# One transfer of 512 KB in place of two of 256 KB for the first batch's x

### What is the reference?

```python
x = L0_attn_x
x = x + 0.5 * ffn(layernorm(x), w_gate, w_up, w_down)
x = x + attention(layernorm(x), wq, wk, wv)     # rotary q and k, softmax over 512 keys
x = x + 0.5 * ffn(layernorm(x), w_gate, w_up, w_down)

def ffn(x, w_gate, w_up, w_down):               # integer weights times 1/127
    return (silu(x @ wg.T) * (x @ wu.T)) @ wd.T
```

### Which lines change?

The two transfers of half a batch (128 rows of 2 KB each) become one of the whole batch (128 rows of 4 KB), with one semaphore for both halves. Batch 1 still comes in two halves.

```diff
-        x_loaded = [[sem(f"x{b}{h}_loaded") for h in range(2)] for b in range(BATCHES)]
+        x_whole_loaded = sem("x0_loaded")
+        x_loaded = [[x_whole_loaded] * 2, [sem(f"x1{h}_loaded") for h in range(2)]]
...
+            def load_first_x():
+                sp.dma_start(resid[:, 0], x[0].rearrange("(p t) d -> p t d", t=TILES)).then_inc(x_whole_loaded, 16)
+
             def load_x(b, half):
...
             def load_all():
-                load_x(0, 0)
-                load_x(0, 1)
+                load_first_x()
                 load_gate_up(0)
                 load_gate_up(1)
                 load_x(1, 0)
```

More of the change, by code:

```diff
@@ L389, in program @@
                     sp.dma_start(down_int, w_down).then_inc(down_loaded, 16)
-                    for b in range(BATCHES):
-                        load_x(b, 0)
-                        load_x(b, 1)
+                    load_first_x()
+                    load_x(1, 0)
+                    load_x(1, 1)
                 for b, (start, stop) in STORES:
```

### What did one profiled run look like?

How to read it: one execution, slowest core, us unless ns; L and a number is a source line. 1 busy time by engine, 2 the same in 40 slices (tenths; PEclk the granted TensorE clock), 3 DMA queues, 4 the chain that set the end, 5 groups by cost and what they waited for, 6 DMA issues and landing times.

```text
span 133.1 us, 2224 instructions; the slowest of 8 cores (131.6 to 133.1 us)
## 1 busy us (share of the span) xinstructions
PE 124.1 (93%) x800; PEld 111.5 (84%) x800; DVE 88.4 (66%) x227; ACT 72.9 (55%) x144; POOL 64.4 (48%) x75
## 2 busy tenths in 40 slices
PE   5979997999999999999997989999999999999970
PEld 5969876998888899779787878888899999999970
DVE  0657796684575967988896886986869277454320
ACT  4055997929999235054551186378166273967300
POOL 2222199049699859715326339156049002487500
PEclk9999999999999999999999999999999999999999
DMA  4799970000000000000000000000000001200022
GB/s 152 140 241 382 317 226 5 0 2 2 0 0 5 0 0 0 0 5 0 0 0 0 0 2 0 5 0 0 0 0 0 5 0 73 85 5 0 0 79 79
DMA packets 3033, 6.02 MB, mean 45 GB/s; under 512 B 592, under 2 KB 720, under 8 KB 3024
## 3 DMA queue, kind: packets, MB, share of 16 engines
q1 hardware_dynamic: 3024, 5.90, 14.3%
HBM read 4.85 MB, written 1.05 MB: 44 GB/s over the span
## 4 chain that ended last, share of the span: by engine, by line


## 5 line engine op out<-in xcount | busy, mean ns | idle before, releaser
L443 POOL TENSOR_TENSOR hid_lo<-hid,hid_hi 128x512 fp32r<-128x512 f32 (+1 forms) x28 | 29.1, 1057 | 21.7 <-ACT hid_hi L533 21.5
L666 DVE TENSOR_TENSOR hid<-gated,up_ps 128x512 f32<-128x512 f32 (+1 forms) x30 | 17.4, 579 | 12.9 <-PE up_ps L759 6.2
L431 POOL TENSOR_TENSOR rstd<-var_eps,minus_half 128x2 f32<-128x2 f32 x12 | 9.3, 777 | 30.7 <-DVE var_eps L626 30.7
L759 PE MATMUL gate_ps<-xt_hi,gate_up_hi 128*128 128x256 f32 (+1 forms) x64 | 17.1, 348 | 0.9 <-ACT gate_up_hi L483 0.9
L533 ACT ACTIVATE hid_hi<-hid 128x512 fp32r<-128x512 f32 (+1 forms) x30 | 15.9, 545 | 3.1 <-DVE hid L666 3.0
L524 ACT ACTIVATE gated<-gate_ps 128x512 f32<-128x512 f32 (+1 forms) x24 | 11.8, 492 | 9.3 <-PE gate_ps L759 8.6
L759 PE MATMUL gate_ps<-xt_lo,gate_up_hi 128*128 128x256 f32 (+1 forms) x64 | 16.5, 339 | 0.1
L759 PE MATMUL up_ps<-xt_lo,gate_up_hi 128*128 128x256 f32 (+1 forms) x64 | 16.3, 336 | 0.0
L759 PE MATMUL up_ps<-xt_hi,gate_up_hi 128*128 128x256 f32 (+1 forms) x64 | 16.3, 336 | 0.0
L759 PEld LDWEIGHTS gate_ps<-xt_lo,gate_up_hi 128*128 128x128 f32 x64 | 11.0, 189 | 1.6 <-DVE xt_lo L649 0.3
L620 DVE BATCH_NORM_STATS2 bn<-resid 128x6 f32<-128x256 f32 x24 | 9.0, 417 | 4.8 <-DMA resid<-x 4.6
(11 more groups left out here) (133 smaller groups left out, 337.6 us busy)
## 6 DMA issues: line engine op xcount, KB each, us to landing
gate_up_int<-gate_up SPq DMA_DIRECT2D x6, 256.0 KB, 7.7
resid<-x SPq DMA_DIRECT2D x4, 256.0 KB, 5.3
turned_qk<-down SPq DMA_DIRECT2D x1, 768.0 KB, 9.5
cross<-qkv SPq DMA_DIRECT2D x2, 256.0 KB, 9.4
rope_sb<-rope SPq DMA_DIRECT2D x1, 512.0 KB, 8.9
out<-resid SPq DMA_DIRECT2D x1, 512.0 KB, 2.9
out<-resid SPq DMA_DIRECT2D x2, 256.0 KB, 2.5
prob<-qkv SPq DMA_DIRECT2D x1, 256.0 KB, 9.8
```

The costliest lines, as they stand in the source:

```text
L431: nc.gpsimd.tensor_tensor(rstd[:, half], var_eps[:, half], minus_half[:], ALU.pow).then_inc(rstd_ready, 1)
L443: nc.gpsimd.tensor_tensor(hid_tile(hid_lo, m), hid[:, m % 3, tokens], hid_tile(hid_hi, m).bitcast(F32), ALU.subtract).then_inc(hid_lo_read ...
L666: nc.vector.tensor_tensor(hid[:, m % 3, tokens], gated[:, m % 2, tokens], up_ps[m % 2][:, tokens], ALU.mult).then_inc(hid_ready, 1)
L759: product = nc.tensor.matmul(out, lhs_t, rhs, start=(first and n == 0), stop=(last and n == len(terms) - 1))
```

### How long did it take before?

| | before |
|---|---|
| time, median of 3 | 134.23 us (134.04 to 134.41) |
| the profiled execution: its own time, its span | 134.88 us, 133.1 us (core 1) |
| TensorE busy of the span | 124.1 us, 93% |
| TensorE busy from 30 to 130 us | 97.6 of 100 us |
| TensorE idle from 8 to 9 us | 0.88 us |
| 16 DMA engines busy from 4 to 18 us | 75% to 110% in each stretch |
| TensorE's granted clock | 1.00 in all stretches up to 130 us |

### What was predicted before the run?

TensorE's first real product, needing x and gate_up weights, was taken to bound the kernel. Core 0's 0.45 us loss put its span 0.25 us above the slowest; part might be caught up: 134.4 us, 8 in 10 between 133.5 and 135.3.

### Did it help?

The kernel now needs 1.7% more time.

The changed kernel takes **136.34 us** (median of 6 runs, 135.64 to 137.49). The kernel before takes 134.09 us (134.04 to 134.41) with three more runs added to the three above. The ratio is 1.0166, 95% interval 1.0118 to 1.0214: 2.25 us slower.

The account below looks back on a forecast made before the run.

Parts of the forecast that it names:

- Where the kernel is bound: After the first ten microseconds TensorE has almost no gap; a shift of its first real product reaches the end nearly whole.
- One issue less, gate_up earlier: At the start, one x issue of about 0.43 us goes; gate_up and everything behind it is issued that much earlier.
- The landing of the whole batch: First statistics wait for all 512 KB, expected in a single transfer near 3.9 us, 0.45 us later than the first half.
- the later x and the earlier weights cancel on core 1: Core 1: xt_hi ends at 8.2 us, weights are there near 7.8 us, so the conversion starts where it did.
- core 0 loses 0.45 us: Core 0: nothing waited for weights, so the later x takes its span from 132.9 to 133.35 us.
- The slower way, a late second half: A whole transfer as late as core 5's second half costs 3.2 us, less 0.86 us weight slack; slower had chance 0.36.

### Why was the prediction wrong?

The forecast was 134.4 us, no change, within 133.5 to 135.3 us; the kernel took 136.34 us. The main cause is the wait for the whole batch: with the two old transfers kept and only the first statistics made to wait for both, the kernel took 136.36 us against 134.51 us for the kernel before beside it (1.0141, interval 1.0110 to 1.0171), nearly all that the change cost beside it (136.62 us). In that run the second half landed 4.4 us after its issue on four cores, against 3.0 to 3.4 us on the other four, and the slowest core sets the time.

- *Where the kernel is bound: right.* A later first product was said to reach the end nearly whole. Between two cores of the run with the wait alone, 1.39 us later data made the span 1.4 us longer; in the changed kernel's profile it was some 0.8 us of 1.2.
- *One issue less, gate_up earlier: right, but worth little.* The issue of x went from 0.86 to 0.39 us, and no core waited for its first gate_up weights any more; core 6, which had waited 1.41 us for them, ended at 132.4 in place of 133.0 us. It doesn't set the time.
- *The landing of the whole batch, put near 3.9 us, 0.45 us behind the first half: this is the step that failed.* It was sized from core 1 of the kernel before, where the second half landed 0.6 us behind the first, and given to all cores. Half the cores were near it (x taken up at 4.00 to 4.05 us), the others at 5.25 to 5.88 us. The time is that of the slowest of eight cores, so what counts is the latest landing among eight in each execution, not the usual one. The kernel before had such a second half on two cores of eight: issued near 1.16 us, it took 5.6 us on core 5 and 4.8 us on core 7, where the other six took 2.9 to 3.5 us. Its statistics had 2.6 to 2.7 us of other work ahead of them, so only 0.51 us of waiting was seen on core 5 and none on core 7. The landings of the two halves in the kernel before (line 360, 0 to 1.5 us), core 5 first, then core 7; the first half is the minimum, the second the maximum:

```profile
DMA to landing us min/median/max: 2.8/4.2/5.6
```
```profile
DMA to landing us min/median/max: 2.6/3.7/4.8
```

- *That the later x and the earlier weights cancel on core 1, and that core 0 loses 0.45 us: wrong with it.* Core 1's x came at 5.27 us, 1.77 us later than before, far over the 0.44 us for which it had waited for weights; core 0's came at 4.04 us, a little earlier than before.
- *The slower way, a late second half, was named with its price, 136.0 us, but as a tail.* It is the usual case for some core of eight. The two profiles with the wait alone had x late (over 5 us) on four cores and on one, the two of the changed kernel on four and on three.
- *Not in the sum at all: TensorE's clock.* In the run with the wait alone, two cores with x at 5.61 and 5.58 us ended at 134.7 and 133.6 us. The slower one had its 22 identity turns done sooner, idled 2.09 us in place of 1.46, and then ran at a mean granted clock of 0.58 from 8 to 12 us: 1.1 us. In the second profile of the changed kernel, a core with x at 5.06 us idled 1.91 us, lost its clock and ended at 134.0 us; two with x at 5.01 and 5.03 us kept it and ended at 132.9 and 133.1 us. Core 4 of the changed kernel shows both prices: x 5.88 - 3.65 = 2.2 us later than on that core before, span 134.9 - 131.6 = 3.3 us longer, which leaves about 1.1 us for the clock.

```profile
8.00:12.00 4.00, 3.93 (x20) 3.81 (x21) 3.86 (x17) 1.63 (x3) 0.69 (x1) 0.58 1.02 282
```
```profile
8.00:12.00 4.00, 3.64 (x29) 3.28 (x30) 3.86 (x16) 1.95 (x4) 0.69 (x1) 1.00 1.05 286
```

These rows are of the first pair from 8 to 12 us, the slower core first: TensorE busy for 3.93 of 4 us with 20 matmuls at a clock of 0.58 (the figure behind the engines' columns), against 29 matmuls in 3.64 us at 1.00.

Why the tail of x is late stays partly open. With all other loads issued only when x had landed, x came at 3.94 to 4.89 us on all eight cores, against 4.00 to 5.88 us and 4.01 to 5.06 us in the two profiles of the changed kernel. So the weights issued right behind x probably take a part in it, which is not shown. Long rows do not: one transfer cut into 2 KB rows was slower still, 138.06 us.

The Trainium skill, "DMA: Bandwidth & Descriptors", in its section "Why a DMA increments its semaphore by 16 and not by 1", says that a transfer runs on up to 16 engines that finish independently, and that only the full count means that all data has landed. The trace agrees as far as it goes: on core 4 of the changed kernel the transfer issued at 0.74 us counts as landed 5.1 us later, and the statistics that wait for the full count start at 5.88 us; no run here shows when each engine's part came. The Trainium skill's "SBUF — State Buffer", in "The DMA setup-cost knee", advises for DMA-bound transfers to coalesce into the largest single transfer. For this load the measurement decides otherwise, 136.34 against 134.09 us: the first user needs only half of the data, and what counts is when that half is there.

### What carries over to other kernels?

A transfer that starts the critical path should hold just what its first user needs. To merge it with the next one saves an issue (0.47 us here) and makes the first user wait for the last packet of both. On eight cores, price such a wait by the latest landing among the cores in the trace, not by the slowest core's own, and look also for landings that other work hides now (here 4.8 us on a core that showed no wait). And where an engine is kept busy for its clock until the data comes, count what a longer gap can do to the clock: with the wait alone, 1.4 us of lateness cost 2.5 us on the core where the clock fell (134.7 against 132.2 us).

### What did the runs show that was not expected?

SyncE's issue time differs with the shape of the transfer: 0.39 us for 128 rows of 4 KB, about 0.56 us for 64 such rows, 0.69 us for 256 rows of 2 KB in one transfer.

The identity turns, the same 22 on every core, ended 0.6 us apart on the two late cores of the run with the wait alone (4.36 and 4.95 us long). On the one that ended sooner the turns took 417 ns each at first and 272 ns at the end; on the other they took 421 ns to the last. So TensorE got faster before its turns were done on one core and not on the other, though the granted clock reads 1.00 for both from the start. The first then idled longer and its clock fell.

The length of the idle time alone doesn't decide that. With one transfer of 2 KB rows, two cores took x up at 6.26 and 6.29 us and idled 2.15 and 2.18 us; the first kept its clock and ended at 134.3 us, the second's fell to 0.50 from 10 us on and it ended at 135.6 us. And with the batch in two transfers of 64 partitions, the core that set the time (135.5 us) idled only 1.56 us, but its 22 turns took 421 ns to the last and the eight after them 1.92 us, the length that goes with the lower clock on the other cores, while the granted clock reads 1.00 throughout. In these first microseconds the lengths of the instructions say more than that figure.
